# A layer-1 tile kept to its 60 different pairs and shared by two slots, with VectorE adding a part, and slots 1 to 4 reordered

## Chip, cores and metric

One core of one Trainium2 chip. The metric is the device time of one execution in microseconds (us), the median of several runs.

## What is computed

```python
e = stack([tbl_f[ids[:, f]] for f in range(24)], axis=1)          # 2048 x 24 x 16
x1 = einsum('bfd,bhd,fho->bod', e, e,  W0.reshape(24, 24, 64))    # layer 1
x2 = einsum('bfd,bhd,fho->bod', e, x1, W1.reshape(24, 64, 64))    # layer 2
x3 = einsum('bfd,bhd,fho->bod', e, x2, W2.reshape(24, 64, 64))    # layer 3
z = concatenate([x1.sum(2), x2.sum(2), x3.sum(2)], axis=1)        # 2048 x 192
h = relu(concatenate([z, dense_ctx], 1) @ W_top1 + b_top1)        # 512
h = relu(h @ W_top2 + b_top2)                                     # 256
y = h @ W_top3
```

All of it is float32. The batch has 2048 rows, 24 fields, 16 numbers a field.

## The kernel before

The batch is cut into 16 tiles of 128 rows, and each tile into two slots of 64 rows; a slot has 1024 columns (64 rows by 16), as two blocks of 512. There are 32 slots. The engines run lists of instructions written out by hand; `slot(q)` of each engine writes the part of slot q, and semaphores join them. `slot(q)` holds layer 2 and 3 of slot q, and layer 1 of slot p = q + 2.

GpSimd gathers rows of the tables (L259). ScalarE (ACT) and VectorE (DVE) split a tile into a rounded part and a rest (`split_hi`, L275; `split_lo`, L550). TensorE (PE) turns a tile (`turn`, L675), and ACT copies it in eight pieces to `x0p` (`copy_turned`, L284).

Layer 1. A product of two fields is had from squares: a matmul with `pair_sums` (`add_pairs`, L698) makes sums of two fields in PSUM, ACT squares them (`square`, L294), and a matmul with weights `w0` adds the squares up (`layer1`, L705). It goes in three tiles c = 0, 1, 2 of 120 sums; tile c holds for each field f the pairs with f + 5c to f + 5c + 4 (modulo 24). Tile 2 (distances 10 to 14) holds each of its 60 different pairs twice, at half weight. Each product of layer 1 is two matmuls on half the columns of the array each, for the two blocks; a float32 matmul has two passes in the trace. The result stands in `acc`, ACT copies it to `x1` (`copy_x1`, L307), and SP loads it spread out to `x1w` (`load_x1w`, L214, eight DMAs of 256 KB).

Layer 2. `spread_x0` (L684) spreads fields over 128 rows in one of two ring buffers of PSUM, DVE multiplies with `x1w` (`product`, L563, twelve of 128x1024 a slot, up to six ahead), and `contract` (L715) adds the twelve up in `acc`. Slot q uses `acc[q % 2]`, and x1 of slot q + 1 stands in the same bank:

```python
if q + 1 < SLOTS:
    pe.wait_ge(x1_copied, q + 2)
```

so slot q begins on PE when x1 of slot q + 1 has been copied out. Layer 3 follows one slot later: `copy_x2` (L319), `turn_x2` (L723), `copy_x2t` (L326), `gram_of` (L734, on quarters of the array), `copy_gram` (L341); every fourth slot `sum_group` (L745, on quarters too) sums four slots, with four ACT copies (`copy_out2`). In odd slots from 9 on parts of the top layers run on PE (L754 to L771).

A slot's order on PE: contractions 0, 1; spread; pair sums c = 0; turn_x2; contractions 2, 3; layer 1 c = 0; contractions 4, 5; spread; pair sums c = 1; a turn in odd slots (else gram); contractions 6, 7; in odd slots layer 1 c = 1; contractions 8, 9; spread; pair sums c = 2; in odd slots gram; contraction 10; in even slots layer 1 c = 1 and every fourth time `sum_group`; layer 1 c = 2; contraction 11. Slots 2 and 4 ("late") turn the tile whose pair sums they need, so these come later; slot 1 has an order of its own (`slot_one`).

## Time and profile before

| what | value |
|---|---|
| runs | 713.49 us median of 3 (713.27 to 717.31) |
| profiled execution | 714.26 us |
| its span, first to last instruction | 712.5 us |
| PE busy | 665.6 us (93%) |
| DVE busy | 503.0 us (71%) |
| ACT busy | 315.8 us (44%) |
| mean granted clock of PE | 0.997 |

The profile follows one execution. Engines are PE (matmuls), PEld (its weight loads), DVE, ACT, POOL (GpSimd) and SP (DMA issues); L705 is line 705 of the kernel. The timeline lists instructions in order of time, merged where they repeat, with the idle time ahead of them and what ended it. The chain is followed back from the last instruction to what released it at each step. A row's end includes the time in which a pipeline empties.

### The profile page before, as it was taken

How to read it: one execution, taken by the hardware profiler on the slowest of the kernel's cores; microseconds unless marked ns; L12 is line 12 of the kernel's file. 1: busy time of each engine (PE TensorE's matmuls, PEld its weight loads, DVE VectorE, ACT ScalarE, POOL GpSimd, SP SyncE). 2: the span in 40 equal slices, each digit the busy share in tenths (PEclk: the TensorE clock that was granted, in tenths of full speed). 3: DMA queues.
4: the chain of work that ended last, by engine and by line, in shares of the span. 5: the costliest groups of instructions: out<-in, count | busy, mean ns of one | idle time of the engine just before them, and what ended most of it. 6: DMA issues, size and time to landing. Idle time of an engine off the chain costs nothing.

```text
span 712.5 us, 11649 instructions
## 1 busy us (share of the span) xinstructions
PE 665.6 (93%) x4577; PEld 261.7 (37%) x4577; DVE 503.0 (71%) x491; ACT 315.8 (44%) x529; POOL 364.1 (51%) x388
## 2 busy tenths in 40 slices
PE   1278988989999999999999999999999999999998
PEld 0122223333334333343334333343333433343356
DVE  6047766867888568487888569487888569487950
ACT  1062535346545443545445453445545453444243
POOL 6777777777777775726666562726656000000000
PEclk9999999999999999999999999999999999999999
DMA  9006476747777647476676647477777637366600
GB/s 156 7 7 131 70 156 108 142 99 131 130 144 143 127 67 144 70 139 128 129 143 130 135 62 142 78 129 130 134 142 131 132 53 144 69 123 133 127 8 1
DMA packets 94083, 77.93 MB, mean 109 GB/s; under 512 B 53221, under 2 KB 62061, under 8 KB 94013
## 3 DMA queue, kind: packets, MB, share of 16 engines
q1 hardware_dynamic: 81741, 74.02, 55.4%
q0 software_dynamic: 12288, 3.17, 3.9%
q8 instruction: 36, 0.59, 0.3%
q14 instruction: 18, 0.15, 0.1%
HBM read 8.97 MB, written 3.15 MB: 17 GB/s over the span
## 4 chain that ended last, share of the span: by engine, by line
PE 87%; POOL 3%; ACT 3%; DVE 2%; issue 2%; DMA 1%; SPq 1%; ACTq 0%; DVEq 0%
PE acc L715 46%; PE acc L705 11%; PE ring L684 5%; PE misc L734 4%; PE misc L745 3%; PE ring L698 3%; PE ring L763 3%; POOL emb L259 3%; PE misc L675 2%; PE misc L723 2%; DVE prod L563 2%; PE ring L754 2%; PE ring L755 1%; PE ring L789 1%; SPq L214 1%
## 5 line engine op out<-in xcount | busy, mean ns | idle before, releaser
L563 DVE TENSOR_TENSOR prod<-ring,x1w 128x1024 f32<-128x1024 f32 x384 | 443.6, 1218 | 141.7 <-PE ring L684 112.6
L259 POOL DMA_INDIRECT emb<-in_table,idx x384 | 363.9, 948 | 185.7 <-issue 137.9
L715 PE MATMUL acc<-prod,w 128*64 128x512 f32 x1536 | 370.0, 604 | 4.8 <-DVE prod L563 2.5
L294 ACT ACTIVATE squares<-ring 120x1024 f32<-120x1024 f32 x89 | 91.0, 1025 | 190.2 <-PE ring L698 190.2
L715 PEld LDWEIGHTS acc<-prod,w 128*64 128x64 f32 x1536 | 97.0, 136 | 193.9 <-issue 140.8
L705 PE MATMUL acc<-squares,w 120*64 120x512 f32 x384 | 98.0, 596 | 0.3 <-ACT squares L294 0.2
L341 ACT ACTIVATE gram<-misc 128x400 f32<-128x400 f32 x64 | 53.4, 895 | 9.7 <-PE misc L734 9.6
L284 ACT ACTIVATE x0p<-misc 48x256 fp32r<-48x256 f32 x120 | 45.4, 379 | 15.3 <-PE misc L675 13.1
L684 PE MATMUL ring<-x0p,wide 48*128 48x512 f32 x192 | 47.9, 496 | 0.4 <-ACT x1w L312 0.4
L684 PEld LDWEIGHTS ring<-x0p,wide 48*128 48x128 f32 x192 | 17.9, 184 | 77.8 <-issue 72.2
L705 PEld LDWEIGHTS acc<-squares,w 120*64 120x64 f32 x384 | 26.4, 137 | 51.6 <-issue 44.6
L698 PE MATMUL ring<-x0p,pair_sums 48*120 48x512 f32 x178 | 35.8, 401 | 5.3 <-ACT x0p L284 2.8
L307 ACT ACTIVATE x<-acc 128x512 f32<-128x512 f32 x32 | 19.2, 599 | 36.6 <-PE acc L705 36.5
L568 DVE TENSOR_REDUCE sum<-x 128x32 f32<-128x512 f32 x32 | 34.0, 1062 | 0.0
L734 PE MATMUL misc<-diag,x2t 64*64 64x100 f32 x1024 | 29.4, 252 | 0.0
L734 PEld LDWEIGHTS misc<-diag,x2t 64*64 64x64 f32 x1024 | 23.1, 132 | 12.0 <-issue 12.0
L577 DVE TENSOR_TENSOR z<-z,odd_sums 64x256 f32<-64x256 f32 x8 | 3.4, 422 | 30.0 <-ACT odd_sums L362 30.0
L319 ACT ACTIVATE x<-acc 128x512 f32<-128x512 f32 x32 | 19.9, 621 | 9.8 <-PE acc L715 9.2
L745 PE MATMUL misc<-gram,w 64*64 64x128 f32 x768 | 22.8, 271 | 0.8 <-ACT gram L341 0.8
L745 PEld LDWEIGHTS misc<-gram,w 64*64 64x64 f32 x768 | 20.9, 133 | 6.9 <-issue 5.2
L326 ACT ACTIVATE x2t<-misc 128x512 f32<-128x512 f32 x32 | 19.0, 592 | 7.8 <-PE misc L723 7.8
L763 PE MATMUL ring<-h,wt 128*128 128x512 f32 x48 | 21.4, 599 | 0.0
(78 smaller groups left out, 294.6 us busy)
## 6 DMA issues: line engine op xcount, KB each, us to landing
x1w<-x SPq DMA_DIRECT2D x248, 256.0 KB
emb<-in_table,idx POOLq DMA_INDIRECT x384
x_rows<-emb_t SPq DMA_DIRECT2D x16, 192.0 KB, 2.4
diag<-x_rows SPq DMA_DIRECT2D x128, 24.0 KB
w<-in_w SPq DMA_DIRECT2D x3, 384.0 KB
wt<-in_wt SPq DMA_DIRECT2D x1, 512.0 KB
wt1a<-in_wt SPq DMA_DIRECT2D x1, 256.0 KB
idx<-in_ids SPq DMA_DIRECT2D x1, 180.0 KB, 3.6
```

Source lines behind the costliest of these rows:

```text
L259: nc.gpsimd.indirect_dma_start(out=emb[:, t % 2, f, :], out_offset=None, in_=x["tables"][f], in_offset=bass.IndirectOffsetOnAxis(ap=idx[:, ...
L284: last = nc.scalar.activation(cols.rearrange("p (g j e b) -> p e g j b", g=GC, e=2, b=CB)[:, odd], rows[:, r], copy)
L294: nc.scalar.activation(squares[:, c, :], sums.rearrange("p k c -> p (k c)"), ACT.Square)\
L341: nc.scalar.activation(gram[:, :, first:first + BB].rearrange("p f (g b r) -> p r g b f", r=2, b=CB)[:, part], misc[part][:, 0:G * CB * GF ...
L563: nc.vector.tensor_tensor(prod[:, (STEPS * q + s) % NZ, :], ring[n % 2].rearrange("p k c -> p (k c)"), x1w[:, q % 2, h, :], ALU.mult).then ...
L684: m = nc.tensor.matmul(ring[n % 2][:, k, :], wide[rows, f, :], x0p[rows, q // 2 % 2, q % 2, :], start=True, stop=True)
L698: m = nc.tensor.matmul(sums[0:ONE, k, :], pair_sums[rows, c, :], x0p[rows, p // 2 % 2, p % 2, :], start=True, stop=True)
L705: m = nc.tensor.matmul(x1_bank(p)[H * k:H * k + H, :], w0[:, c, :], squares[:, c, k * BLK:(k + 1) * BLK], start=c == 0, stop=c == 2)
L715: m = nc.tensor.matmul(acc[q % 2][H * k:H * k + H, :], w1[:, h * FGS + f, :], z[:, k * BLK:(k + 1) * BLK], start=s == 0, stop=s == STEPS - 1)
L734: m = nc.tensor.matmul(misc[part][H * k:H * k + H, g * width:(g + 1) * width], x2t[rows, g, k, :], diag[rows, q % 2, k * G + g, :, :], sta ...
L745: m = nc.tensor.matmul(misc[k][H * odd:H * odd + H, 0:GP * BB], w2[rows, f, :], gram[rows, 1 + f, :], start=c == 0, stop=c == FC - 1)
L763: m = nc.tensor.matmul(ring[b][:, m_, :], wt2[:, k, m_ * 128:(m_ + 1) * 128], h1[:, k, :], start=k == 0, stop=k == 3)
```

## The change

From slot p = 8 on (`PAIRED`), two slots of a tile share the third tile of layer 1. In the first of them (p even, made in slot q = p - 2) `add_third_pairs` makes the 60 different sums for both (first's in rows 0 to 59, second's in rows 64 to 123), ACT squares 128 rows at once, and `layer1_thirds` weights them with four matmuls on quarters of the array: the first's into its `acc`, the second's into the ring. ACT copies the second's part to `third` ahead of the first's x1. In the second slot layer 1 has two tiles, and DVE adds `third` to `acc` and writes `x1` (`add_third`) in place of ACT's copy. The weights `w0_pair` are folded by one matmul at the start, with `fold` and `third_sums` made by DVE. In slots 2 and 4 the first pair sums wait for four of the eight copies of the turned tile (`half_turned`), gram and layer 1 go ahead of contraction 10, and layer 1 ends ahead of contraction 11; in slot 4 `sum_group` comes last. In slot 1 the last products of layer 1 go ahead of contraction 5, and the split of tile 1 stands behind DVE's first product instead of its second.

```diff
 GP = 4
+PAIRED = 8
 GROUPS = SLOTS // GP
...
         own_part = sb("own_part", [ONE, 1])
+        fold = sb("fold", [ONE, 128])
+        w0_pair = sb("w0_pair", [128, H])
+        third_sums = sb("third_sums", [128, 2, 128], F32R)
+        third = sb("third", [128, BLK])
         mix = sb("mix", [ONE, 3, ONE])
...
             return acc[0 if p == 2 else (p + 1) % 2]
+
+        def squares_of(p, c):
+
+            if p < PAIRED:
+                return 3 * p + c + 1
+            return 3 * PAIRED + 5 * ((p - PAIRED) // 2) + 3 * (p % 2) + c + 1
+
+        def thirds_of(p):
+
+            return (p - PAIRED) // 2 + 1
...
                 act.wait_ge(turned, t + 1)
-                for odd in range(2):
-                    rows = pair[64 * odd:64 * odd + TURNED].rearrange("p k (j r g b) -> p r g (k j) b", r=4, g=GC, b=CB)
-                    for r in range(4):
+                for r in range(4):
+                    for odd in range(2):
+                        rows = pair[64 * odd:64 * odd + TURNED].rearrange("p k (j r g b) -> p r g (k j) b", r=4, g=GC, b=CB)
                         cols = x0p[64 * (r % 2):64 * (r % 2) + TURNED, t % 2, r // 2, :]
...
                                                     rows[:, r], copy)
+                    if r == 1:
+                        last.then_inc(half_turned, 1)
                 last.then_inc(turn_copied, 1)
...
-                act.wait_ge(sums_ready, 3 * p + c + 1)
+                act.wait_ge(sums_ready, squares_of(p, c))
                 if c == 0 and p > 0:
                     act.wait_ge(x1_ready, p)
-                sums = (pair if b is None else ring[b])[0:ONE]
-                nc.scalar.activation(squares[:, c, :], sums.rearrange("p k c -> p (k c)"), ACT.Square)\
+                height = 128 if c == 2 and p >= PAIRED else ONE
+                sums = (pair if b is None else ring[b])[0:height]
+                nc.scalar.activation(squares[0:height, c, :], sums.rearrange("p k c -> p (k c)"), ACT.Square)\
                     .then_inc(squared, 1)
...
                 nc.scalar.activation(x1[:, p % 2, :], x1_bank(p)[:, :], copy).then_inc(x1_copied, 1)
+
+            def copy_third(p, b):
+
+                act.wait_ge(x1_ready, p + 1)
+                if p > PAIRED:
+                    act.wait_ge(x1_copied, p)
+                nc.scalar.activation(third[:, :], ring[b][:, 0, :], copy).then_inc(third_copied, 1)
...
                     square(p, 1, n % 2)
+                    square(p, 2, n % 2)
                     copy_gram(q - 1, 0)
-                    square(p, 2, n % 2)
                     copy_gram(q - 1, 1)
                     copy_x1(p)
-                elif t is not None:
+                elif t is not None and p < PAIRED:
                     square(p, 2, n % 2)
...
                     copy_gram(q - 1, 1)
-                elif sums == "plain":
+                elif t is not None:
+                    copy_gram(q - 1, 0)
+                    copy_gram(q - 1, 1)
+                elif sums == "plain" and (p < PAIRED or p % 2 == 0):
                     square(p, 2, n % 2)
...
                     copy_out2(q // GP - 1)
-                if t is None and sums == "plain":
+                if sums == "plain" and p >= PAIRED and p % 2 == 0:
+                    copy_third(p, n % 2)
+                    copy_x1(p)
+                elif t is None and sums == "plain" and p < PAIRED:
                     copy_x1(p)
...
             act.wait_ge(w0_mixed, 1)
-            nc.scalar.activation(w0[:, 0, :], ring[0][0:ONE, 1, 0:H], copy).then_inc(w0_copied, 1)
+            nc.scalar.activation(w0[:, 0, :], ring[0][0:ONE, 1, 0:H], copy)
+            nc.scalar.activation(w0_pair[:, :], ring[1][:, 0, 0:H], copy, scale=0.5).then_inc(w0_copied, 1)
             act.wait_ge(gathered_most, 16 * MOST)
...
+            def add_third(p):
+
+                dve.wait_ge(third_copied, thirds_of(p))
+                dve.wait_ge(x1_ready, p + 1)
+                for h in range(HGS):
+                    dve.wait_ge(x1w_in[p % 2][h], loads_of(p - 2))
+                dve.wait_ge(x1_summed, p - 1)
+                nc.vector.tensor_tensor(x1[:, p % 2, :], x1_bank(p)[:, :], third[:, :], ALU.add).then_inc(x1_copied, 1)
+
             def sum_x1(p):
...
                         split_lo(t)
-                    if s == 1 and q == 1:
+                    if s == 0 and q == 1:
                         split_lo(1)
...
                         sum_x1(q + 1)
+                if q % 2 == 1 and PAIRED <= q + 2 < SLOTS:
+                    add_third(q + 2)
...
                         nc.vector.tensor_tensor(picked[:, k, :], field[:, 0:F], field[:, first:first + F], ALU.add)
+            nc.vector.memset(third_sums[:, :, :].bitcast(F32), 0.0).then_inc(pads_zeroed, 1)
+            dve.wait_ge(pads_zeroed, 6)
+            for j in range(2):
+                for k in range(2):
+                    first = 64 * j + F * k
+                    nc.vector.tensor_tensor(third_sums[:, j, first:first + F], field[:, 0:F],
+                                            field[:, 2 * SHC + k:2 * SHC + k + F], ALU.add)
+                first = 64 * j + 2 * F
+                nc.vector.tensor_tensor(third_sums[:, j, first:first + FC], field[:, 0:FC], field[:, FC:F], ALU.add)
+            shifted = ident[0:ONE, 0:ONE].rearrange("p (f k) -> p k f", k=SHC)
...
+                first = 64 * j + 2 * F
+                nc.vector.tensor_tensor(fold[:, first:first + FC], shifted[:, 2, 0:FC], shifted[:, 2, FC:F], ALU.add).then_inc(fold_done, 1)
             for f in range(FGS):
...
-                pe.wait_ge(squared, 3 * p + c + 1)
-                for k in range(2):
-                    m = nc.tensor.matmul(x1_bank(p)[H * k:H * k + H, :], w0[:, c, :], squares[:, c, k * BLK:(k + 1) * BLK],
-                                         start=c == 0, stop=c == 2)
-                if c == 2:
+                pe.wait_ge(squared, squares_of(p, c))
+                last = 1 if p >= PAIRED and p % 2 == 1 else 2
+                for k in range(2):
+                    m = nc.tensor.matmul(x1_bank(p)[H * k:H * k + H, :], w0[:, c, :], squares[0:ONE, c, k * BLK:(k + 1) * BLK],
+                                         start=c == 0, stop=c == last)
+                if c == last:
                     m.then_inc(x1_ready, 1)
+
+            def add_third_pairs(p, b):
+
+                for j in range(2):
+                    for k in range(2):
+                        rows = slice(64 * k, 64 * k + TURNED)
+                        m = nc.tensor.matmul(ring[b][:, k, :], third_sums[rows, j, :], x0p[rows, p // 2 % 2, j, :], start=j == 0, stop=j == 1)
+                m.then_inc(sums_ready, 1)
+
+            def layer1_thirds(p, b):
+
+                pe.wait_ge(squared, squares_of(p, 2))
+                for k in range(2):
+                    for j in range(2):
+                        rows = slice(64 * j, 64 * j + 64)
+                        out = x1_bank(p) if j == 0 else ring[b][:, 0, :]
+                        m = nc.tensor.matmul(out[H * k:H * k + H, :], w0_pair[rows, :], squares[rows, 2, k * BLK:(k + 1) * BLK],
+                                             start=j == 1, stop=True)
+                m.then_inc(x1_ready, 1)
...
                 nb = q // 8 - 1
+                first, second = plain and p >= PAIRED and p % 2 == 0, plain and p >= PAIRED and p % 2 == 1
+                second_before = q + 1 > PAIRED and q % 2 == 0
...
-                if q + 1 < SLOTS:
-                    pe.wait_ge(squared, 3 * (q + 1) + 3)
+                if q + 1 >= SLOTS or second_before:
+                    pe.wait_ge(multiplied, products_of(n - 1))
                 else:
-                    pe.wait_ge(multiplied, products_of(n - 1))
+                    pe.wait_ge(squared, squares_of(q + 1, 2))
+                    if q % 2 == 1 and q + 1 >= PAIRED:
+                        pe.wait_ge(third_copied, thirds_of(q + 1))
                 if q >= 1:
...
                 contract(q, 7)
-                if plain and t is not None:
+                if second or plain and t is not None:
                     layer1(p, 1)
...
                     pe.wait_ge(multiplied, products_of(n + 1))
-                    pe.wait_ge(turn_copied, t + 1)
+                    pe.wait_ge(half_turned, t)
                     add_pairs(p, 0, (n + 1) % 2)
...
                     spread_x0(n + 3)
-                if plain or late:
+                if first:
+                    pe.wait_ge(multiplied, products_of(n + 2))
+                    add_third_pairs(p, n % 2)
+                elif plain and not second or late:
                     pe.wait_ge(multiplied, products_of(n + 2))
...
                     gram_of(q - 1)
+                if late:
+                    layer1(p, 0)
+                    pe.wait_ge(squared, 3 * p + 2)
+                    add_pairs(p, 2, n % 2)
                 contract(q, 10)
-                if t is None:
-                    if plain:
-                        layer1(p, 1)
-                    if q >= GP and q % GP == 0:
-                        pe.wait_ge(gram_copied, 2 * q)
-                        sum_group(q // GP - 1)
-                    if plain:
-                        layer1(p, 2)
-                else:
-                    if plain:
-                        layer1(p, 2)
-                    if late:
-                        layer1(p, 0)
-                        pe.wait_ge(squared, 3 * p + 2)
-                        add_pairs(p, 2, n % 2)
-                        layer1(p, 1)
-                    if q >= GP and q % GP == 0:
-                        pe.wait_ge(gram_copied, 2 * q)
-                        sum_group(q // GP - 1)
+                if late or plain and t is None and not second:
+                    layer1(p, 1)
+                if t is None and q >= GP and q % GP == 0:
+                    pe.wait_ge(gram_copied, 2 * q)
+                    sum_group(q // GP - 1)
+                if first:
+                    layer1_thirds(p, n % 2)
+                elif late or plain and not second:
+                    layer1(p, 2)
                 contract(q, 11)
-                if late:
-                    layer1(p, 2)
+                if late and q >= GP:
+                    pe.wait_ge(gram_copied, 2 * q)
+                    sum_group(q // GP - 1)
...
                 contract(1, 4)
+                pe.wait_ge(squared, 7)
+                add_pairs(2, 2, None)
                 pe.wait_ge(x2_copied, 1)
                 layer1(2, 0)
-                add_pairs(2, 2, None)
+                pe.wait_ge(squared, 8)
+                spread_x0(5)
+                layer1(2, 1)
+                layer1(2, 2)
                 contract(1, 5)
-                layer1(2, 1)
-                spread_x0(5)
-                layer1(2, 2)
                 turn_x2(0)
...
                 m = nc.tensor.matmul(ring[0][0:ONE, 1, 0:H], mix[:, c, :], w0a[:, c, :], start=c == 0, stop=c == 2)
+            pe.wait_ge(fold_done, 2)
+            m = nc.tensor.matmul(ring[1][:, 0, 0:H], fold[:, :], w0a[:, 2, :], start=True, stop=True)
             m.then_inc(w0_mixed, 1)
```

PE, from the last spread of slot 12 (a first slot with a `sum_group`) into slot 13 (a second slot), before:

```order
L684 MATMUL ring<-x0p,wide 128x512 x2
L698 MATMUL ring<-x0p,pair_sums 120x512 x2
L715 MATMUL acc<-prod,w 64x512 x2
L705 MATMUL acc<-squares,w 64x512 x2
L745 MATMUL misc<-gram,w 64x128 x48
L705 MATMUL acc<-squares,w 64x512 x2
L715 MATMUL acc<-prod,w 64x512 x6
L684 MATMUL ring<-x0p,wide 128x512 x2
L698 MATMUL ring<-x0p,pair_sums 120x512 x2
L723 MATMUL misc<-ident,x 128x128 x4
L715 MATMUL acc<-prod,w 64x512 x4
L705 MATMUL acc<-squares,w 64x512 x2
```

and after:

```order
L750 MATMUL ring<-x0p,wide 128x512 x2
L782 MATMUL ring<-x0p,third_sums 128x512 x4
L801 MATMUL acc<-prod,w 64x512 x2
L772 MATMUL acc<-squares,w 64x512 x2
L831 MATMUL misc<-gram,w 64x128 x48
L792 MATMUL acc<-squares,w_pair 64x512
L792 MATMUL ring<-squares,w_pair 64x512
L792 MATMUL acc<-squares,w_pair 64x512
L792 MATMUL ring<-squares,w_pair 64x512
L801 MATMUL acc<-prod,w 64x512 x6
L750 MATMUL ring<-x0p,wide 128x512 x2
L764 MATMUL ring<-x0p,pair_sums 120x512 x2
```

The four matmuls of the weighting with `w_pair` stand where two of `layer1` stood, and the pair sums ahead of them are four.

PE, the rest of slot 13, from its turn on, before:

```order
L675 MATMUL misc<-ident,parts 128x128 x8
L715 MATMUL acc<-prod,w 64x512 x4
L705 MATMUL acc<-squares,w 64x512 x2
L715 MATMUL acc<-prod,w 64x512 x4
L684 MATMUL ring<-x0p,wide 128x512 x2
L698 MATMUL ring<-x0p,pair_sums 120x512 x2
L734 MATMUL misc<-diag,x2t 64x100 x16
L715 MATMUL acc<-prod,w 64x512 x2
L705 MATMUL acc<-squares,w 64x512 x2
L715 MATMUL acc<-prod,w 64x512 x6
```

and after:

```order
L741 MATMUL misc<-ident,parts 128x128 x8
L801 MATMUL acc<-prod,w 64x512 x4
L772 MATMUL acc<-squares,w 64x512 x2
L801 MATMUL acc<-prod,w 64x512 x4
L750 MATMUL ring<-x0p,wide 128x512 x2
L820 MATMUL misc<-diag,x2t 64x100 x16
L801 MATMUL acc<-prod,w 64x512 x8
```

The pair sums behind the spread and the product of layer 1 ahead of contraction 11 are gone.

ACT, slot 12 from its last square on, before:

```order
L294 ACTIVATE squares<-ring 120x1024
L351 ACTIVATE z<-gram 64x4x32 x2
L361 ACTIVATE z<-misc 64x4x32
L362 ACTIVATE odd_sums<-misc 64x128
L361 ACTIVATE z<-misc 64x4x32
L362 ACTIVATE odd_sums<-misc 64x128
L307 ACTIVATE x<-acc 128x512
L319 ACTIVATE x<-acc 128x512
```

and after:

```order
L316 ACTIVATE squares<-ring 128x1024
L380 ACTIVATE z<-gram 64x4x32 x2
L390 ACTIVATE z<-misc 64x4x32
L391 ACTIVATE odd_sums<-misc 64x128
L390 ACTIVATE z<-misc 64x4x32
L391 ACTIVATE odd_sums<-misc 64x128
L336 ACTIVATE third<-ring 128x512
L329 ACTIVATE x<-acc 128x512
L348 ACTIVATE x<-acc 128x512
```

The copy to `third` stands ahead of x1's copy, which slot 13 of PE waits for.

PE, slot 2, from its first pair sums to its end and the start of slot 3, before:

```order
L698 MATMUL ring<-x0p,pair_sums 120x512 x2
L715 MATMUL acc<-prod,w 64x512 x4
L684 MATMUL ring<-x0p,wide 128x512 x2
L698 MATMUL ring<-x0p,pair_sums 120x512 x2
L734 MATMUL misc<-diag,x2t 64x100 x16
L715 MATMUL acc<-prod,w 64x512 x2
L705 MATMUL acc<-squares,w 64x512 x2
L698 MATMUL ring<-x0p,pair_sums 120x512 x2
L705 MATMUL acc<-squares,w 64x512 x2
L715 MATMUL acc<-prod,w 64x512 x2
L705 MATMUL acc<-squares,w 64x512 x2
L715 MATMUL acc<-prod,w 64x512 x4
```

and after:

```order
L764 MATMUL ring<-x0p,pair_sums 120x512 x2
L801 MATMUL acc<-prod,w 64x512 x4
L750 MATMUL ring<-x0p,wide 128x512 x2
L764 MATMUL ring<-x0p,pair_sums 120x512 x2
L820 MATMUL misc<-diag,x2t 64x100 x16
L772 MATMUL acc<-squares,w 64x512 x2
L764 MATMUL ring<-x0p,pair_sums 120x512 x2
L801 MATMUL acc<-prod,w 64x512 x2
L772 MATMUL acc<-squares,w 64x512 x4
L801 MATMUL acc<-prod,w 64x512 x6
```

Layer 1's first product and the last pair sums now stand ahead of contraction 10, and contraction 11 (the first two of the last row's) behind all of layer 1.

## Rows read from the trace of the kernel before

**Rows 1.** The page, the chain that ended last, shares of the span by engine
```profile
PE 87%; POOL 3%; ACT 3%; DVE 2%; issue 2%; DMA 1%; SPq 1%; ACTq 0%; DVEq 0%
```

**Rows 2.** Timeline of PE: start us, us, line, operation, tiles, count [idle before, releaser]
```profile
30.53 6.49 PE L974 MATMUL acc<-w,ident 128*128 128x512 f32 x8 [15.74 <-DMA emb<-in_table,idx]
...
69.79 1.18 PE L675 MATMUL misc<-ident,parts 128*128 128x128 f32 x8 [1.86 <-DVE parts L550]
...
99.72 4.65 PE L715 MATMUL acc<-prod,w 128*64 128x512 f32 x12 [2.17 <-DVE prod L563]
...
109.27 0.49 PE L698 MATMUL ring<-x0p,pair_sums 48*120 48x512 f32 x2 [1.42 <-ACT x0p L284]
...
111.89 0.40 PE L698 MATMUL ring<-x0p,pair_sums 48*120 48x512 f32 x2
...
118.86 1.94 PE L715 MATMUL acc<-prod,w 128*64 128x512 f32 x8 [0.70 <-ACT x L307]
...
149.67 0.40 PE L698 MATMUL ring<-x0p,pair_sums 48*120 48x512 f32 x2
...
155.05 2.85 PE L745 MATMUL misc<-gram,w 64*64 64x128 f32 x96 [0.85 <-ACT gram L341]
...
160.47 1.94 PE L715 MATMUL acc<-prod,w 128*64 128x512 f32 x8 [0.70 <-ACT x L307]
```

**Rows 3.** Windows: stretch, us; busy us (count) of five engines; clock, DMA, GB/s
```profile
101.00:103.00 2.00, 2.00 (x6) 0.48 (x6) 2.00 (x3) 0.00 (x0) 1.70 (x2) 0.52 0.90 142
103.00:105.00 2.00, 2.00 (x8) 0.46 (x5) 2.00 (x3) 0.00 (x0) 1.39 (x3) 0.63 0.77 180
```

**Rows 4.** Chain in order of time, ends of slots 12 and 13: start us, us
```profile
317.38 2.78 PE misc L745 x96
...
322.03 0.00 issue
...
335.89 0.43 PE ring L684 x2
336.32 0.23 PE ring L698 x2
336.55 0.85 PE misc L734 x32
337.40 1.01 PE acc L715 x4
338.41 0.86 PE acc L705 x4
```

**Rows 5.** Timeline of ACT, slots 1, 2 and 12
```profile
81.62 0.60 ACT L307 ACTIVATE x<-acc 128x512 f32<-128x512 f32 x1 [2.29 <-PE acc L705]
...
106.01 3.11 ACT L284 ACTIVATE x0p<-misc 48x256 fp32r<-48x256 f32 x8 [7.70 <-PE misc L675]
...
118.21 0.60 ACT L307 ACTIVATE x<-acc 128x512 f32<-128x512 f32 x1 [0.95 <-PE acc L705]
118.70 0.59 ACT L319 ACTIVATE x<-acc 128x512 f32<-128x512 f32 x1
...
321.38 0.60 ACT L307 ACTIVATE x<-acc 128x512 f32<-128x512 f32 x1
```

**Rows 6.** Waits of PE's weight loads, 130 to 600 us: total, times, longest
```profile
PEld acc L715 <- ACT x L307: 19.0, 24, 1.6
```

**Rows 7.** Timeline of DVE, slots 2, 4 and 13
```profile
98.44 3.49 DVE L563 TENSOR_TENSOR prod<-ring,x1w 128x1024 f32<-128x1024 f32 x3 [2.02 <-DMA x1w<-x]
...
105.83 4.61 DVE L563 TENSOR_TENSOR prod<-ring,x1w 128x1024 f32<-128x1024 f32 x4
...
144.41 4.60 DVE L563 TENSOR_TENSOR prod<-ring,x1w 128x1024 f32<-128x1024 f32 x4
...
336.46 4.62 DVE L563 TENSOR_TENSOR prod<-ring,x1w 128x1024 f32<-128x1024 f32 x4 [1.63 <-PE ring L684]
```

**Rows 8.** The page, costliest groups: passes of 512 columns on the whole array
```profile
L763 PE MATMUL ring<-h,wt 128*128 128x512 f32 x48 | 21.4, 599 | 0.0
```

14 lines of the change are left out of this document (11 added, 3 removed).

## Prediction

> **What bounds the kernel now.** I read the chain of work that ended last first: TensorE (PE) holds 87% of it, and no other engine over 3% [rows 1]. So the question of every edit is what it takes from PE's row of work, and where PE then waits. Next I read PE's timeline for its idle times, and the other engines only around those. From slot 5 on PE stands still hardly anywhere; before, there are waits to see: 1.86 us ahead of the turn of tile 1, 2.17 us in slot 2 for products, 1.42 us in slot 2 and again in slot 4 for ScalarE's (ACT's) eight copies of a turned tile, 0.70 us for the copy of x1 behind slots 2 and 4, and 0.85 us ahead of the sum of a group [rows 2]. Behind the 2.17 us the granted clock is 0.52 and 0.63 in two stretches of 2 us (1.2 GHz instead of 2.4 for part of them) [rows 3]: 0.48 and 0.37 of 2 us, 1.7 us of PE's work lost. The row of 1.42 us stands for two of its kind, in slots 2 and 4. Of the paired slots the end of a slot matters: at 322.03 slot 13 begins [rows 4] when the copy of x1, 321.38 to 321.98 [rows 5], has just ended, and 24 times from 130 to 600 us a weight load of PE waited for that copy [rows 6]. It costs PE next to nothing now, as the last product of the slot runs meanwhile, but there is nothing to spare: what is put ahead of this copy shows in full.
>
> **The profiled execution** took 714.26 us (span 712.5 and 1.8 around it), 0.77 above the median of 713.49. I make the sum as a difference and take it from the median.
>
> **Part 1, the paired slots** (12 pairs: first slots 6, 8, ... 28, second slots 7, ... 29).
>
> Removed from the second slot: one group of pair sums, 0.23, and one product of layer 1, 0.86 [rows 4]: 1.09 us. Both lie in PE's own row. Their ACT work (a square and a copy of x1) lay beside PE. Behind them nothing else is late: VectorE (DVE) stands idle 1.63 us ahead of its next four products [rows 7], and the new sum on DVE, 128x512 where a product of 128x1024 takes about 1.2, should take 0.6 to 0.7 and fits in there. Its inputs are in time by the order: the product of layer 1 that it waits for comes behind product 7 of the slot, the sum behind product 11. Queued behind it on DVE are the next slot's products, which wait for PE's spread anyway; SP's eight loads of x1 of a second slot can start earlier than now, those of a first slot 0.49 later (below); DVE's wait of 1.63 ends with PE, not with a load, so they have time to spare. 12 x 1.09 = 13.1 us gone.
>
> Added to the first slot: the pair sums of the third tile are four matmuls instead of two, 0.23 more. The weighting is four matmuls on quarters of the array (64 rows by 64 columns) instead of two on halves. No row has quarters with 512 columns, so bounds: a lone pass of 512 columns takes 21.4 / 48 = 0.45 [rows 8]; a product of layer 1 has four passes in 0.86, so two run side by side. The sum of a group has 96 passes of 128 columns on quarters; at a quarter of 0.43 each they would take 10.3 in a row, and took 2.78 [rows 4], so 3.7 side by side. From above: two wide, eight passes are 1.72; from below: four wide, 0.86. I take 0.86, as the sum of a group is the nearest row. A change of the array's division costs 0.15 (a product behind quarters 1.01 instead of 0.86 [rows 4]); ahead of the four matmuls it is paid in the six first slots in which no sum of a group runs before them. Behind them it is hidden by the wait that follows:
>
> ACT now copies the second's part out of the ring ahead of x1. Two such copies in a row begin 0.49 apart (118.21, 118.70 [rows 5]). As x1's copy had nothing to spare, slot q+1 begins 0.49 later. In the six slots with a sum of a group ACT's copies of that sum end at the same time as now, so there it is 0.49 too. PE's new wait for that copy, ahead of the spread two contractions on, is over by then. Per first slot: 0.23 + 0.15 + 0.49 = 0.87 without a sum of a group, 0.72 with one; 6 x 0.87 + 6 x 0.72 = 9.5 us given back.
>
> What is late next: at the start of a first slot PE's pair sums wait for the fourth product. It is ready at 336.46 + 4.62 = 341.08. PE without the 0.23 and the 0.86 gets there at 336.32 + 0.85 + 1.01 + 3 x 0.86 + 0.43 = 341.19, less some 0.1, as a row of the chain ends only when PE has drained [rows 4, 7]: about level, and I put 0.1 on each of 11 slots, 1.1 us. Part 1: -13.1 + 9.5 + 1.1 = -2.5 us.
>
> The Trainium skill, TensorEngine Tiling (Array Packing), Tiling Modes, says that a change of the tiling mode drains TensorE. The 0.15 above is this case's number for it. By the rule alone each of the 12 groups of quarters would pay on its way out as well, 12 x 0.15 = 1.8 more, and part 1 would be -0.7. Here PE waits for the copy at that place, so I leave it out of the sum; it is part of rival (d).
>
> **Part 2, slots 1 to 4.** The split of tile 1 comes one product earlier on DVE, 1.13 (4.62 for four less 3.49 for three [rows 7]), so the turn starts at 68.66 instead of 69.79 [rows 2]. What PE keeps of that lies between 0 and 1.13, as DVE's products of slot 1 wait for loads too, which come no sooner; I take 0.8. Contraction 5 then moves behind the last product of layer 1, 0.86: x1 of slot 2, copied from 81.62 now [rows 5], is copied 1.7 earlier, from 79.9 (0.9 to 2.0). The load of slot 2's operand starts with that copy, and DVE's fourth product there starts when it lands: at 98.44 now, with the DMA as releaser [rows 7], at 96.7 then. From there DVE runs without a gap; its last four products, 105.83 to 110.44 [rows 7], end at 108.7.
>
> PE comes to that point later today, for three reasons that go: half the clock behind the wait, the turn after it, and the 1.42 for all eight copies (they end at 106.01 + 3.11 = 109.12 [rows 5]; the change waits for four). The second pair sums of slot 2, at 111.89 now [rows 2], then wait for DVE alone and start at 108.75: 3.1 gained. Behind them PE has pair sums 0.23, gram 0.85, layer 1 1.01, pair sums again with a change of division 0.43, a contraction 1.01, two products 1.72 and the last contraction 0.86, 6.1 in all, under which the last copy of x1 is hidden. Slot 3 begins at 114.9 instead of 118.86: -4.0 us.
>
> Slot 4 likewise: the wait of 1.42 goes, but the next pair sums, at 149.67, wait for DVE's products that end at 144.41 + 4.60 = 149.01 [rows 2, 7], so only 0.6 is kept there. Then 6.1, and the sum of a group (2.85), now last, so that 0.85 and 0.70 go: slot 5 begins at 158.1 instead of 160.47 [rows 2]: -2.4 us. Part 2: -6.4 us.
>
> **Part 3, ahead of slot 0.** DVE has 18 small operations more, PE one small matmul, ACT one copy. No row shows them; at a tenth of the 1.2 of a product each they are an estimated 2 us. PE waits 15.74 us for gathered rows before it warms up at 30.53 [rows 2]; that hides them, and without it they would cost those 2. I take 0.
>
> **Sum**: -2.5 - 6.4 = -8.9 us, so 713.49 - 8.9 = 704.6 us.
>
> **The rivals.** (a) *Slot 2 pays back.* PE still idles in slot 2 for the load: 2.17 less the 1.7 by which it lands sooner, plus the 0.9 by which PE is there sooner, some 1.4 us. If half the clock is granted behind it once more, the turn there is late again and 1.7 us of PE's work goes [rows 3]; a load that lands no sooner costs the same 1.7. Either way: 706.3. For it speaks that today's fall came behind such a wait; against it that the wait is to be a third shorter, and that PE's next contractions come 1.7 sooner.
>
> (b) *The quarters don't run four wide.* Eight passes two wide are 0.86 more per pair, 12 x 0.86 = 10.3 us, all on PE and ahead of the copies: 704.6 + 10.3 = 714.9, slower than before. It decides from 0.74 a pair on, where the 8.9 is eaten. For it: only streams of 100 and 128 columns run on quarters here. Against it: those 3.7 side by side [rows 4].
>
> (c) *The added copy costs nothing*, if PE had work to put there: the 12 x 0.49 = 5.9 go, 698.7. Against it: the order has the copy of x1 behind it, and PE's next instruction waits for both.
>
> The Trainium skill, TensorEngine Tiling (Array Packing), Performance Considerations, warns that tiling speeds up TensorE but not the emptying of PSUM, which may become the bottleneck. Rows 5 agree: the two copies of 0.6 are what the next slot waits for. By that rule (c) is out.
>
> (d) *Part 1 doesn't do what it says*: the first slots lose all that the second ones gain. The drain on the way out of the quarters showing in full is 1.8 of the 2.5, other waits of PE in the first slots the rest; only part 2 stays, 713.49 - 6.4 = 707.1. For it: the gain is a small difference of 13.1 and 10.6. Against it: what the drain delays is hidden by a longer wait.
>
> **How the numbers follow.** The forecast has 0.52 (702.5 to 706.5: 0.12 either way in each of the 12 pairs, and 0.5 in part 2), (a) 0.18, (d) 0.14, (b) 0.12, (c) 0.04. A measurement of this kernel tells about 1% (7.1 us, so below 706.4) from no change. Faster: 0.48 of the forecast, (c), and 0.08 of (a), which lies at that bound: 0.60. Slower by over 1% needs quarters one after another (3 x 0.86 a pair, 31 us, less 8.9): 0.04 of (b). Within 1%: the rest, 0.36. The range 701.5 to 708.5 holds the forecast, (a) and (d) with what each may be off, and leaves out (b) and (c).
>
> **What would show it.** In the profile after: eight passes of the new weighting in 0.9 to 1.1 us (1.8: (b)); PE idle 0.3 to 0.7 us ahead of each second slot with ACT's copy as the releaser, 12 times, some 6 us in all (none: (c)); DVE's new sum inside an idle time, no wait behind it; second slots about 1.1 shorter, first slots 0.7 to 0.9 longer; x1 of slot 2 copied at about 80, slot 3 from about 115, slot 5 from about 154 (158.1 less slot 3's 4.0); no stretch at half the clock near 100 us (one: (a)). The forecast is wrong if a second slot isn't shorter, or if slot 2's products come no sooner.

## The result, and the profile after

The changed kernel takes 709.16 us (median of 7 runs, 708.36 to 711.04), the kernel before, run beside it, 715.34 (7 runs, 713.27 to 717.31): ratio 0.9915, 95% interval 0.9896 to 0.9934. The prediction of 704.6 was 4.6 us too low, and the time lies 0.7 above its range. The profiled execution took 709.16 us with a span of 707.3, which is 5.2 under the span of before.

The chain that ended last, by engine, and the costliest PE group (busy, mean ns, idle ahead of it and most of its releaser) on the page after:

```profile
PE 81%; DVE 5%; ACT 4%; issue 3%; POOL 3%; DMA 2%; SPq 1%; ACTq 0%; DVEq 0%
...
L801 PE MATMUL acc<-prod,w 128*64 128x512 f32 x1536 | 368.2, 602 | 7.2 <-ACT x L329 4.2
```

PE still holds the chain, but 87% [rows 1] has become 81%, with 5% on DVE and 4% on ACT. PE's busy time fell by much less, from 665.6 to 660.8 us; for the rest, the chain now passes over new waits. The second line has the largest of them: 4.2 us ahead of contractions (L801, was L715) for the copy of x1 (L329, was L307). PE's timeline has the places, in the order of rows 2:

```profile
41.08 4.49 PE L772 MATMUL acc<-squares,w 120*64 120x512 f32 x12
...
57.65 5.37 PE L801 MATMUL acc<-prod,w 128*64 128x512 f32 x24 [0.74 <-issue]
...
70.07 1.18 PE L741 MATMUL misc<-ident,parts 128*128 128x128 f32 x8 [0.72 <-DVE parts L586]
...
74.98 1.08 PE L801 MATMUL acc<-prod,w 128*64 128x512 f32 x4 [0.43 <-DVE prod L599]
...
99.49 3.34 PE L801 MATMUL acc<-prod,w 128*64 128x512 f32 x12 [1.29 <-DVE prod L599]
...
110.25 0.50 PE L764 MATMUL ring<-x0p,pair_sums 48*120 48x512 f32 x2 [0.76 <-DVE prod L599]
...
155.71 1.94 PE L801 MATMUL acc<-prod,w 128*64 128x512 f32 x8
...
317.85 0.65 PE L801 MATMUL acc<-prod,w 128*64 128x512 f32 x2 [0.49 <-ACT x L329]
...
331.63 0.49 PE L750 MATMUL ring<-x0p,wide 48*128 48x512 f32 x2
332.06 0.92 PE L820 MATMUL misc<-diag,x2t 64*64 64x100 f32 x32
...
336.49 0.50 PE L750 MATMUL ring<-x0p,wide 48*128 48x512 f32 x2
337.03 0.50 PE L764 MATMUL ring<-x0p,pair_sums 48*120 48x512 f32 x2
337.46 0.66 PE L809 MATMUL misc<-ident,x 128*128 128x128 f32 x4
338.05 1.94 PE L801 MATMUL acc<-prod,w 128*64 128x512 f32 x8
...
350.34 0.64 PE L792 MATMUL acc<-squares,w_pair 64*64 64x512 f32 x1
...
350.37 0.64 PE L792 MATMUL ring<-squares,w_pair 64*64 64x512 f32 x1
350.82 0.59 PE L792 MATMUL acc<-squares,w_pair 64*64 64x512 f32 x1
...
351.36 1.08 PE L801 MATMUL acc<-prod,w 128*64 128x512 f32 x4
352.64 1.94 PE L801 MATMUL acc<-prod,w 128*64 128x512 f32 x8 [0.20 <-ACT x L329]
...
667.73 4.17 PE L801 MATMUL acc<-prod,w 128*64 128x512 f32 x16
```

What is to be seen, from the top. Slot 0 begins at 57.65, 1.40 later than before. The wait ahead of tile 1's turn fell from 1.86 to 0.72 (the split comes sooner), but a wait for products stands at 74.98. In slot 2 the wait of 2.17 is 1.29; the 1.42 for eight copies, ahead of the first pair sums, is gone, and 0.76 for products stands ahead of the second (110.25). Slot 5 begins at 155.71 without a wait. At the end of a first slot PE waits 0.49 (317.85) or shows 0.20 (352.64) for the copy of x1. The new weighting (L792) runs four passes wide: four begin between 350.34 and 350.37, the next four from 350.82. At 336.49 a first slot begins its spread, and 0.54 later its pair sums; where nothing waits it is 0.33 or 0.34. ACT's and DVE's timelines at these places:

```profile
316.72 0.60 ACT L336 ACTIVATE third<-ring 128x512 f32<-128x512 f32 x1
317.21 0.59 ACT L329 ACTIVATE x<-acc 128x512 f32<-128x512 f32 x1
```

```profile
73.70 3.48 DVE L599 TENSOR_TENSOR prod<-ring,x1w 128x1024 f32<-128x1024 f32 x3 [1.43 <-DMA x1w<-x]
...
330.57 0.68 DVE L609 TENSOR_TENSOR x<-acc,third 128x512 f32<-128x512 f32 x1
332.27 4.62 DVE L599 TENSOR_TENSOR prod<-ring,x1w 128x1024 f32<-128x1024 f32 x4 [1.03 <-PE ring L750]
...
653.83 9.14 DVE L599 TENSOR_TENSOR prod<-ring,x1w 128x1024 f32<-128x1024 f32 x8 [0.77 <-PE ring L750]
662.89 1.09 DVE L613 TENSOR_REDUCE sum<-x 128x32 f32<-128x512 f32 x1
663.90 6.86 DVE L599 TENSOR_TENSOR prod<-ring,x1w 128x1024 f32<-128x1024 f32 x6
```

The copy of the second's part begins 0.49 ahead of x1's (316.72, 317.21). DVE's new sum (0.68) lies in an idle time, as forecast. DVE's next four products end at 332.27 + 4.62 = 336.89, and the pair sums that need the fourth begin at 337.03. From 653.83 on DVE has no gap: in slot 30 it is the bound, and PE's 16 passes at 667.73 take 4.17 where others take 3.65. Windows of PE's granted clock, in the columns of rows 3:

```profile
41.00:43.00 2.00, 2.00 (x10) 0.70 (x10) 0.00 (x0) 1.44 (x2) 1.70 (x2) 0.73 0.08 8
43.00:45.00 2.00, 2.00 (x8) 0.37 (x4) 0.00 (x0) 0.00 (x0) 1.39 (x3) 0.50 0.07 4
...
101.00:103.00 2.00, 1.95 (x10) 0.38 (x6) 2.00 (x3) 0.00 (x0) 1.64 (x2) 1.00 0.92 133
103.00:105.00 2.00, 2.00 (x14) 1.26 (x14) 2.00 (x3) 0.58 (x2) 1.39 (x3) 1.00 0.84 173
```

The half clock near 101 us is gone; one stands near 43 us instead, under layer 1 ahead of slot 0, whose 12 passes at 41.08 take 4.49. In PE's timeline of before they take 2.80:

```profile
41.38 2.80 PE L705 MATMUL acc<-squares,w 120*64 120x512 f32 x12
```

### The profile page after: what moved, and what is told of

Same layout as the page of the kernel before. It is cut to its first block, busy times and chain, and to the rows that moved or that the text cites. A ratio compares the mean times of both kernels' runs of the same rounds, so it can differ in the third digit from the quotient of the medians.

```text
span 707.3 us, 11695 instructions
## 1 busy us (share of the span) xinstructions
PE 660.8 (93%) x4579; PEld 259.7 (37%) x4579; DVE 511.8 (72%) x521; ACT 302.8 (43%) x518; POOL 364.0 (51%) x388
## 4 chain that ended last, share of the span: by engine, by line
PE 81%; DVE 5%; ACT 4%; issue 3%; POOL 3%; DMA 2%; SPq 1%; ACTq 0%; DVEq 0%
PE acc L801 41%; PE acc L772 9%; PE ring L750 5%; DVE prod L599 4%; PE misc L820 4%; PE misc L831 3%; PE ring L849 3%; POOL emb L278 3%; PE ring L764 3%; PE misc L809 2%; PE misc L741 2%; PE ring L840 2%; DMA x1w<-x 2%; PE ring L841 1%; SPq L233 1%
## 5 line engine op out<-in xcount | busy, mean ns | idle before, releaser
L801 PE MATMUL acc<-prod,w 128*64 128x512 f32 x1536 | 368.2, 602 | 7.2 <-ACT x L329 4.2
L801 PEld LDWEIGHTS acc<-prod,w 128*64 128x64 f32 x1536 | 96.6, 136 | 200.2 <-issue 143.3
L316 ACT ACTIVATE squares<-ring 120x1024 f32<-120x1024 f32 (+1 forms) x77 | 78.7, 1024 | 179.4 <-PE ring L764 145.6
L772 PE MATMUL acc<-squares,w 120*64 120x512 f32 x288 | 75.3, 609 | 0.3 <-ACT squares L316 0.2
L370 ACT ACTIVATE gram<-misc 128x400 f32<-128x400 f32 x64 | 51.2, 906 | 38.0 <-PE misc L820 38.0
L772 PEld LDWEIGHTS acc<-squares,w 120*64 120x64 f32 x288 | 20.3, 139 | 40.2 <-issue 36.6
L764 PE MATMUL ring<-x0p,pair_sums 48*120 48x512 f32 x130 | 27.6, 421 | 4.2 <-DVE x0p L720 1.4
L348 ACT ACTIVATE x<-acc 128x512 f32<-128x512 f32 x32 | 19.3, 602 | 16.8 <-PE acc L801 16.8
L809 PE MATMUL misc<-ident,x 128*128 128x128 f32 x128 | 20.9, 286 | 0.3 <-ACT x L348 0.3
```

Of the source, the lines that this page charges most:

```text
L316: nc.scalar.activation(squares[0:height, c, :], sums.rearrange("p k c -> p (k c)"), ACT.Square)\
L370: nc.scalar.activation(gram[:, :, first:first + BB].rearrange("p f (g b r) -> p r g b f", r=2, b=CB)[:, part], misc[part][:, 0:G * CB * GF ...
L764: m = nc.tensor.matmul(sums[0:ONE, k, :], pair_sums[rows, c, :], x0p[rows, p // 2 % 2, p % 2, :], start=True, stop=True)
L772: m = nc.tensor.matmul(x1_bank(p)[H * k:H * k + H, :], w0[:, c, :], squares[0:ONE, c, k * BLK:(k + 1) * BLK], start=c == 0, stop=c == last)
L801: m = nc.tensor.matmul(acc[q % 2][H * k:H * k + H, :], w1[:, h * FGS + f, :], z[:, k * BLK:(k + 1) * BLK], start=s == 0, stop=s == STEPS - 1)
```

## The experiments

All kernels ran beside the kernel before. A slot's start is the start of PE's row with its first contraction; its length is the distance to the next start. All times in us; "low clock" is where windows show half the clock, the last 3 us of the span left out.

| kernel | ratio, 95% | span | slot 0 starts | slots 0+1 | slot 2 | slot 4 | slots 6 to 29 | slot 30 | low clock |
|---|---|---|---|---|---|---|---|---|---|
| before | 1 | 712.5 | 56.25 | 36.94 | 25.67 | 24.79 | 482.2 | 13.90 | 101 |
| before, again | one run | 712.8 | 57.40 | 36.94 | 24.89 | 24.81 | 482.1 | 13.90 | 53, 101 |
| after | 0.9915 [0.9896, 0.9934] | 707.3 | 57.65 | 36.29 | 22.51 | 22.46 | 481.4 | 14.39 | 42 |
| slots 1 to 4 alone | 0.9910 [0.9894, 0.9926] | 707.4 | 57.06 | 36.68 | 22.60 | 22.46 | 482.0 | 13.89 | 41 |
| pairs alone | 0.9989 [0.9975, 1.0003] | 714.2 | 57.33 | 38.61 | 25.13 | 24.81 | 481.2 | 14.39 | 41, 72, 103 |
| x1 first | 0.9829 [0.9809, 0.9848] | 702.5 | 57.78 | 37.28 | 22.03 | 22.45 | 475.9 | 14.38 | 53 |
| spread early | 0.9891 [0.9872, 0.9910] | 705.3 | 56.35 | 37.04 | 22.28 | 22.47 | 480.6 | 13.83 | none |
| both of these | 0.9835 [0.9813, 0.9858] | 700.5 | 56.67 | 37.11 | 22.47 | 22.45 | 475.2 | 13.85 | none |
| slot 1 alone | 0.9963 [0.9948, 0.9979] | 713.7 | 55.84 | 41.18 | 23.18 | 24.81 | 482.1 | 13.90 | 76 |
| slot 1 alone, again | one run | 711.8 | 57.18 | 37.57 | 23.59 | 24.79 | 482.0 | 13.89 | 41 |
| slots 2 and 4 alone | 0.9934 [0.9910, 0.9958] | 707.8 | 55.81 | 37.12 | 23.62 | 22.46 | 482.1 | 13.90 | 100 |
| turn first | 0.9866 [0.9850, 0.9883] | 700.5 | 57.14 | 36.78 | 22.12 | 22.47 | 474.9 | 14.39 | 41 |
| all three | 0.9855 [0.9838, 0.9871] | 700.9 | 57.38 | 36.81 | 22.18 | 22.45 | 475.6 | 13.84 | 42 |

**Slots 1 to 4 alone.** The kernel before with part 2 of the change: the split at `s == 0`, `half_turned`, the orders of slot 1 and of the late slots as in the diff of the change, and nothing else of it.

> The kernel before with part 2 alone: slots 1 to 4 in the new order, every slot from 6 on as before, and no set-up added ahead of slot 0. In the profile after, slot 2 is 3.2 us and slot 4 2.3 us shorter, but slot 0 starts 1.4 later and slot 2 0.75 later, in place of 0.85 earlier. Theory: that loss comes with part 1's work ahead of slot 0 (and the half clock seen there at 41.9 to 45.3 us). Then here slot 0 starts near 56.3, slot 3 near 114.9 and slot 5 near 154.2, and the span is about 706.2 (6.3 under the 712.5 of before). Rival: the reorder itself makes slot 1 longer. Then slot 0 starts at 56.3 all the same, but slot 3 near 116.0 and slot 5 near 155.5, and the span is about 707.5. If the half clock of before near 101 us comes back in slot 2, some 1.7 more in either.

Measured: 708.97 us, span 707.4, as good as the whole change. Slot 0 starts at 57.06 with none of part 1's set-up, and PE's timeline of this kernel has the same slow row:

```profile
40.49 4.49 PE L708 MATMUL acc<-squares,w 120*64 120x512 f32 x12
```

Both theories are wrong on the start: the late start is a stretch of half clock that this kernel meets too. From slot 0 to slot 5 it is 98.55 here (97.9 by the theory, 99.2 by the rival), 98.06 after and 104.22 before, so part 2 yields 5.7 by itself, as much as the whole change.

**Pairs alone.** The kernel after with the old order of slots 1 to 4.

> The kernel after with slots 1 to 4 in the old order: part 1 alone, set-up included. Theory (from the profile after): the pairs from slot 6 to 29 give 0.85 us in all and slot 30 takes 0.5 of it back, so from the start of slot 5 on the gain is 0.35 us (from there to the end of the contractions), and with the start up to 1.4 us later the span is 712.2 to 713.6, no faster than before. Rival (the prediction's part 1): the tie at the start of a first slot is worth 0.1, the pairs give 2.5 us, span near 710.0. On the start: if the added set-up brings the half clock ahead of slot 0, it shows here as well, with slot 0 near 57.6.

Measured: 715.02 us, ratio not to be told from 1. The slots 6 to 29 give 0.97 against the profile of before and slot 30 takes 0.49, as the theory has it; the 2.5 of the prediction are not there. The span is above the expected, because this profile has three stretches of half clock (the second makes slots 0 and 1 1.67 longer than before), as the windows show:

```profile
41.00:43.00 2.00, 2.00 (x8) 0.61 (x6) 0.00 (x0) 1.11 (x2) 1.70 (x2) 0.60 0.07 8
...
73.00:75.00 2.00, 2.00 (x8) 0.29 (x4) 0.63 (x1) 1.94 (x6) 1.39 (x3) 0.50 0.62 174
103.00:105.00 2.00, 2.00 (x6) 0.48 (x6) 2.00 (x4) 0.00 (x0) 1.39 (x3) 0.50 0.90 100
```

**x1 first.** ACT's two copies exchanged:

```diff
-                    copy_third(p, n % 2)
                     copy_x1(p)
+                    copy_third(p, n % 2)
```

> The kernel after with ACT's two last copies of a first slot exchanged: x1 is copied first, the second's part behind it. Theory: PE's idle time ahead of a second slot (0.49 us in the six pairs with a sum of a group, 0.20 in the other six in the profile after) is that copy's price; it goes and nothing takes its place, as PE asks for the second's part only two contractions on. Six times 0.49 and six times 0.20 to 0.49 is 4.1 to 5.9 us: span 701.4 to 703.2 (after: 707.3). Rival: PE is only early and then waits for DVE's products, which a slot's length feeds: the idle time moves to the pair sums of the next slot, and the span falls by under 2 us, 705.3 or more. Second rival: the copy of the second's part is then late for PE's spread two contractions on, and each slot gets 0.2 to 0.5 back there: 705 or more as well.

Measured: 703.69 us, span 702.5. The first slots are some 0.48 shorter with a sum of a group and 0.38 without, and the second slots behind the latter 0.05 or 0.06: 5.5 us in all over the slots 6 to 29. The theory holds, in the upper half of its bounds, and both rivals fall: the 0.20 that a row showed in slots without a sum was not all that the copy cost there, since a row's end holds PE's draining too. ACT's and PE's timelines:

```profile
316.03 0.60 ACT L329 ACTIVATE x<-acc 128x512 f32<-128x512 f32 x1
316.52 0.60 ACT L336 ACTIVATE third<-ring 128x512 f32<-128x512 f32 x1
```

```profile
315.60 2.59 PE L801 MATMUL acc<-prod,w 128*64 128x512 f32 x10
```

The passes at 315.60 run from the last contractions of slot 12 into slot 13 without the idle 0.49.

**Spread early.** In the second slots without a top layer:

```diff
                 contract(q, 8)
+                early = second and not top_a and not top_b
+                if early:
+                    pe.wait_ge(squared, squares_of(p, 1))
+                    spread_x0(n + 3)
                 contract(q, 9)
...
-                if q + 1 < SLOTS:
+                if q + 1 < SLOTS and not early:
                     spread_x0(n + 3)
```

> The kernel after, with the spread that feeds DVE's next four products put one contraction earlier in the second slots 7, 13, 15, 21, 23 and 29; the other second slots stay as they are. Theory: the pair sums at the start of a first slot wait some 0.27 us for DVE's fourth product (the tie that the prediction put at 0.1). Behind the six changed slots DVE starts 0.86 sooner and that wait goes: first slots 8, 14, 16, 22 and 24 start their pair sums 0.2 to 0.3 sooner after their spread and are that much shorter, slots 10, 12, 18, 20, 26 and 28 are as after; 1.2 to 1.8 us in all with slot 30, span 705.5 to 706.1 (after: 707.3). Rival: the 0.27 is PE's own (a change of the array's division, a drain) and no wait for DVE: nothing changes, 707.3, in the changed slots either. Second rival: the earlier spread takes the place of work that covered ACT's square, and PE waits there instead: as long or longer than after.

Measured: the first slots 8, 14, 16, 22 and 24 are 0.29 to 0.31 shorter, the other first slots as after (within 0.02), and slot 30 0.56. Five of the changed second slots are 0.15 longer each (slot 29 is not), so 1.3 us remain, 0.75 up to slot 29 and 0.56 in slot 30; the other 0.7 of the span lies ahead of slot 6, in a profile that has no stretch of half clock. The first theory holds, and the 0.30 is DVE's lateness. PE's timeline has the same place as after's 336.49, and DVE's the products of slot 30:

```profile
335.76 0.50 PE L750 MATMUL ring<-x0p,wide 48*128 48x512 f32 x2
336.10 0.40 PE L764 MATMUL ring<-x0p,pair_sums 48*120 48x512 f32 x2
336.43 0.65 PE L809 MATMUL misc<-ident,x 128*128 128x128 f32 x4
337.01 1.94 PE L801 MATMUL acc<-prod,w 128*64 128x512 f32 x8
```

```profile
656.33 4.62 DVE L599 TENSOR_TENSOR prod<-ring,x1w 128x1024 f32<-128x1024 f32 x4 [0.22 <-PE ring L750]
```

The pair sums follow 0.34 behind the spread instead of 0.54, and the turn 0.33 behind them instead of 0.43. In slot 30 DVE has a gap again, so that it isn't the bound there.

**Both of these.** The two edits together.

> The kernel after with both: x1 copied ahead of the second's part, and the earlier spread in slots 7, 13, 15, 21, 23 and 29. Measured apart, the first took 5.47 us off the slots 6 to 29, the second 0.75 there and 0.56 in slot 30. Theory: they lie at different ends of a first slot and add: 6.8 us off the span of after, 700.5 with a stretch of half clock at the start as there, 699.5 without; a median near 702. Rival: with first slots shorter DVE is late elsewhere and the two share one reserve: the span stays at that of the first alone, 701.9 to 702.5 us, and the median near 703.7.

Measured: 702.76 us, span 700.5 with no stretch of half clock. Over the slots 6 to 29 6.1 us came off after's time (expected 6.2), and 0.54 in slot 30: they add. The span is 1.0 above the 699.5 expected without a stretch, and all of that lies ahead of slot 6: it starts at 173.87, hardly sooner than the 174.04 of after with its stretch. By the medians this isn't to be told from the exchange alone (both intervals overlap); by the slots it is the better of the two. On the page the idle time ahead of contractions is now

```profile
L801 PE MATMUL acc<-prod,w 128*64 128x512 f32 x1536 | 367.6, 602 | 3.7 <-DVE prod L599 2.7
```

with the copy of x1 no longer the main releaser.

**Slot 1 alone, and slots 2 and 4 alone.** Part 2 in two halves: the split at `s == 0` with the order of `slot_one`, and `half_turned` with the order of the late slots.

> The kernel before with slot 1's part alone: tile 1 split one product earlier, and slot 1's pair sums, spread and layer 1 ahead of contraction 5. Slots 2 and 4 as before. Theory: the start of slot 2 gains nothing, as DVE's products of slot 1 wait for loads that come no sooner (0.2 later to 0.2 earlier than before, relative to the start of slot 0), and slot 2 gains only what the earlier copy of x1 takes off its wait of 2.17, about 0.4 to 0.9, because ACT's eight copies still set its second half. Span about 711.6 to 712.3 where before has 712.5, with equal stretches of half clock. Rival (the prediction's term): 0.8 us kept in slot 1, slot 2 starting that much sooner. A third reading: the sooner operand ends the half clock near 101 us as well, and 1.7 goes in slot 2 at once.

> The kernel before with the new order of slots 2 and 4 alone (the wait for four of the eight copies, the third pair sums ahead of contraction 10, the sum of a group last); slot 1 as before. Slot 4 does not depend on slot 1's part, so it is 2.3 us shorter in every theory. Theory A: slot 2's gain needs slot 1's part too, since the operand of slot 2 lands at 98.4 as before; then DVE's products set the second pair sums, and slot 2 is 1.4 to 2.0 shorter instead of 3.2. Span near 708.2 to 708.8 with stretches as in the profile before. Theory B: slot 2's own order gives nearly all: slot 2 is 2.8 to 3.2 shorter, span near 707.

The first profile of slot 1 alone has half the clock from 76.3 us on in slot 1, which makes slots 0 and 1 4.2 longer and says nothing of the term. A second profile of the same kernel:

> Slot 1's part alone once more, for a profile without the two stretches of half clock that fell into slot 1 (76.3 to 83.1 us) in its first one. Theory: slots 0 and 1 together last 36.3 to 37.3 us, as in every kernel with that part and no stretch there (36.94 in before): nothing of the 0.8 us is kept. Slot 2 is then 1.0 to 1.7 us shorter than the 24.9 to 25.7 of before, by the earlier operand. Rival: 36.1 or less (the prediction's 0.8 kept), or slot 2 no shorter.

```profile
69.61 1.18 PE L675 MATMUL misc<-ident,parts 128*128 128x128 f32 x8 [0.73 <-DVE parts L550]
75.80 1.08 PE L715 MATMUL acc<-prod,w 128*64 128x512 f32 x4 [1.72 <-DVE prod L563]
```

The wait ahead of the turn is 1.13 shorter, and 1.72 of waiting for the fourth product follow; slots 0 and 1 last 37.57, a little beyond the expected 36.3 to 37.3, and nothing of the 0.8 is kept. Slot 2 is 1.3 shorter than in the second profile of before and 2.1 than in the first. Neither profile of slot 1 alone has half the clock in slot 2, where both profiles of before have it, as the third reading of the first expectation had it; so these numbers hold the earlier operand and the clock together.

Slots 2 and 4 alone: slot 2 is 2.05 shorter than in the first profile of before, 1.27 than in the second, slot 4 2.33; the wait in slot 2 is 2.71 there, with half the clock behind it. The number is nearer to theory A, but the stretch of half clock is in it. Either part alone brings about two thirds of slot 2's gain, and both together the whole (3.07 with slots 1 to 4 alone, against the first profile of before). By the medians the two parts add: 0.9963 and 0.9934 apart, 0.9910 together.

**The kernel before, again.**

> The kernel before itself, for a second profile: its runs show mean clocks of 0.992 to 0.998, the profile shown 0.997. Theory: stretches of half clock of 3.4 us each come and go from run to run in the old order, up to three of them (ahead of slot 0 near 41, in slot 1 near 72, in slot 2 near 102 us), as in the profile of part 1 alone; the changed kernel, which shows one or none, meets fewer of them. Then a run at 0.992 or 0.993 shows three, slot 0 starts near 57.6 instead of 56.25, and the span is about 714.4. Rival: the stretch ahead of slot 0 comes only in changed kernels; then none is seen there, at whatever clock.

Measured: 714.57 us at a mean clock of 0.995, two stretches, one of them ahead of slot 0:

```profile
53.00:55.00 2.00, 2.00 (x6) 0.48 (x6) 0.83 (x1) 1.02 (x1) 1.58 (x2) 0.50 0.09 8
...
101.00:103.00 2.00, 2.00 (x8) 0.68 (x6) 2.00 (x3) 0.00 (x0) 1.65 (x2) 0.50 0.88 97
```

The rival falls: a stretch ahead of slot 0 comes without the change. There are two and not three in this run, whose clock is above the 0.992 or 0.993 that the theory spoke of.

**Turn first, and all three.** If PE stands 0.30 for DVE there, other work can fill it: in first slots `turn_x2(q - 1)`, with its waits, goes ahead of `add_pairs(p, 0, n % 2)`. Once with the exchange of copies (turn first), once with the early spread as well.

> The kernel after with x1 copied ahead of the second's part, and in every first slot the turn of x2 (four small transposes, 0.66 us of PE) ahead of the pair sums instead of behind them. No earlier spread. Theory: PE stands 0.30 us ahead of those pair sums for DVE's fourth product in the 11 first slots from 8 on; the turn, which needs nothing of DVE, fills that time, so slots 8 to 28 (first ones) are 0.30 shorter each than with the copies exchanged alone (17.60 to 17.30, 20.40 to 20.10): 3.3 us, span 699.2 where that kernel has 702.5. Rival: the turn's own input, the copy of x2, or the squares that the pair sums feed come late instead, and the idle time moves to the turn or to the next spread: under 1 us, 701.5 or more.

> The turn of x2 ahead of the pair sums on top of both earlier edits (copies exchanged, earlier spread in six second slots). Theory: the six first slots behind a slot without the earlier spread (10, 12, 18, 20, 26, 28) still hold the 0.30 tie and lose it: 1.8 us, span 698.7 from 700.5; in the other first slots the tie is gone already and nothing changes, so the 0.15 that the earlier spread costs in each of its six slots stays, and against the kernel with the turn alone the pairs are 0.9 longer, slot 30 0.54 shorter. Rival: as there, the idle time only moves; 700 or more.

Measured: 704.20 and 703.07 us. The first slots from 8 on are 0.09 to 0.13 shorter than with the exchange alone, not 0.30 (1.0 us over the slots 6 to 29); with the early spread the slots that had lost the tie already got 0.18 or 0.19 longer by the turn's place. Neither theory named this. The 1.0 is of the slots alone: the median of turn first is no better than that of the exchange (704.20 against 703.69). PE's timeline, turn first:

```profile
334.17 0.49 PE L750 MATMUL ring<-x0p,wide 48*128 48x512 f32 x2
334.59 0.66 PE L809 MATMUL misc<-ident,x 128*128 128x128 f32 x4
335.18 0.49 PE L764 MATMUL ring<-x0p,pair_sums 48*120 48x512 f32 x2
335.60 1.94 PE L801 MATMUL acc<-prod,w 128*64 128x512 f32 x8
```

No row has an idle time, yet from spread to contraction it takes 1.43; with the early spread and the old order 1.25 (335.76 to 337.01), and after 1.56. So the turn fills the wait, and the order itself costs PE 0.18. The rows show where: two matmuls of 48 rows that stand by themselves take 0.42 or 0.43 to the next start (spread and pair sums here, and after's spread at 331.63), but next to each other the two groups take 0.67 (335.76 to 336.43 with the early spread). What in PE makes the difference stays open.

## Why the prediction missed

**Where the 4.6 us went.** 0.8 of it is the base: the profiled run of before took 714.26, the sum was taken from 713.49. The sum was -8.9; the contractions of the profiled run end 5.1 earlier, which is 3.8 less. By stretches of that run: the start of slot 0 +1.4 (forecast 0), slots 0 to 4 -6.2 (forecast -6.4), slots 6 to 29 -0.8 (forecast -2.5), slot 30 +0.5 (forecast 0).

**Part 1: a term mis-sized, a place not seen.** Its large terms held. A second slot is 1.10 shorter (forecast 1.09). A first slot without the tie is 0.89 longer without a sum of a group (slot 6: 17.72 for 16.83; forecast 0.87) and 0.67 with one (slots 16 and 24 with the early spread: 20.58 and 20.59 for 19.92 and 19.91; forecast 0.72). The quarters run four wide, DVE's sum is hidden. The term that failed is the tie: "about level, and I put 0.1 on each of 11 slots". It is 0.30, shown by the early spread, 3.3 us in place of 1.1. The sum had put the fourth product and PE at one time within 0.1, and so they are: in the rows after the product ends at 336.89, 0.07 behind the 336.82 (336.49 and 0.33) at which PE would be there. But from the product's end to the pair sums (337.03) it is 0.14 more, and the turn stands 0.10 later behind them than where nothing waits. The prediction priced the lateness alone, not these two. With 0.30 the terms give -13.2 + 5.3 + 4.0 + 3.3 = -0.6, measured -0.8. Slot 30 is the same lateness: DVE starts its products behind PE's late spread in slot 29, has eight to do without a gap, then a sum and more, and with the earlier spread the 0.5 is gone. The prediction asked there only whether DVE's new sum fits in, not when the next products begin.

**Part 2: its sizes right in slots 2 and 4, a term of 0.8 that isn't there in the mean.** Slot 4 gave 2.33 (forecast 2.4, though the printed terms, 149.01 + 6.1 + 2.85 = 157.96, make 2.5). Slot 2 is 3.2 shorter after, by the causes named: the wait for eight copies and the half clock there are gone, and DVE's products decide. The weak term is "I take 0.8" of the 1.13 that the split brings. Slot 0 is 1.12 shorter in all nine profiles with that part (13.53 for 14.65). But slot 1 then waits for the fourth product, whose operand comes by DMA (DVE's row at 73.70): 0.43 to 1.72 in the eight of these profiles that have no half clock in slot 1. Slots 0 and 1 last 36.94 in both profiles of before, and 36.29 to 37.57, 36.9 in the mean, in those eight. In the profile of after 0.65 happened to be kept, so the term is no large part of its 3.8. The prediction named this wait and chose the wrong end of its bounds for most profiles. x1 of slot 2 was copied at 81.50, not near 80; counted from the start of slot 0 this is 1.52 sooner than before (forecast 1.7).

**Part 3: 0 was right for the work, not for the run.** From layer 1's row ahead of slot 0 (41.08 after, 41.38 before) to the start of slot 0 it is 14.9 us in the five profiles with no half clock ahead of slot 0, 16.6 in the six with a stretch near 41 us and 16.2 in the two with one near 53, with and without the set-up. So the stretch cost 1.7 in the profile of after, and PE had come to that row 0.3 sooner: together the 1.4. That row begins at 40.58 to 41.79 in the seven profiles with the set-up and at 40.49 to 41.38 in the six without, 41.16 and 40.93 in the mean; whether the set-up costs these 0.2 can't be told from this.

**The rivals.** (a) isn't what happened: no low clock near 101 us after. (b) falls by the rows at 350.34 and 350.82. (c) falls as it stood, and comes true by the exchange of copies: the added copy cost 5.5 of the forecast 5.9, and the exchange gives that back. By the Trainium skill, TensorEngine Tiling (Array Packing), Performance Considerations, the copy out of PSUM may become the bottleneck of a tiled product. The 0.48 and 0.38 of a first slot agree. What counted was the order of the two copies, though, so the prediction's step from there to "(c) is out" did not hold. Rows 5 did not show it either: of their two copies the second is of x2, and only x1's is what the next slot waits for. (d) is nearest: part 1 gave 0.35 net, and 707.1 is the nearest of the five times, though 2 us under the median. Its "other waits of PE in the first slots" are the tie; a drain on the way out is small against that. Some of it may show where the copy no longer covers it: slot 6 of the exchange is 0.51 longer than before where pair sums and way in make 0.38. The Trainium skill, TensorEngine Tiling (Array Packing), Tiling Modes, says that changing the mode drains TensorE; by that rule the other 0.13 would be the way out. No run here has it alone.

**The base.** The runs of before have mean clocks from 0.992 to 0.998: in one set of 17 runs eleven at 0.992 or 0.993 took 715.7 to 716.9 us, three at 0.997 or 0.998 took 713.6 to 714.2. The 713.49 that the sum was taken from is such a time with little lost; the median of more runs is near 715.3. The new order of slots 1 to 4 loses less: 3 of 37 runs of the seven kernels with all of part 2 are below 0.997, but 24 of 36 of before (in three sets) and 7 of 12 with the pairs alone. With this goes that the medians differ by 6.2 us and the two profiled spans, with one such stretch each in the slots or ahead of them, by 5.2. What in the order keeps the clock up is not shown by an edit of its own, but the thirteen profiles say what PE did before the clock fell in slots 0 to 2. Behind each of the five waits of 1.99 to 2.71 us it fell to half: four times in slot 2 with slot 1's old order (before, twice; the pairs alone; slots 2 and 4 alone) and once in slot 1 (slot 1 alone). Behind the wait of 1.85 or 1.86 ahead of tile 1's turn it fell in one of four profiles, and behind the shorter ones, up to 1.72, in none. In the seven kernels with all of part 2 the wait in slot 2 is 1.11 to 1.67, and that ahead of the turn 0.72 or 0.73. PE's rows behind such waits in the second profile of before, the first of slot 1 alone, and slots 2 and 4 alone:

```profile
100.32 4.49 PE L715 MATMUL acc<-prod,w 128*64 128x512 f32 x12 [1.99 <-DVE prod L563]
...
74.97 1.08 PE L715 MATMUL acc<-prod,w 128*64 128x512 f32 x4 [2.23 <-DVE prod L563]
...
99.61 4.49 PE L718 MATMUL acc<-prod,w 128*64 128x512 f32 x12 [2.71 <-DVE prod L566]
```

## What to carry to other kernels

Ahead of a slot's gate, put the copy that the gate waits for first: exchanging two copies of 0.6 us gave 5.5 us here, where the pairs with the other order gave 0.35. Where a sum finds two engines level, don't book the tie at nearly nothing: here a level finish cost 0.30 each time, and starting the late engine's input one step sooner took it away, for 0.15 in the slot ahead. A wait shortened on one engine is worth something only if the next thing that it waits for comes sooner too; ask that of the DMA first.

## What the runs showed of the hardware

The stretch of half clock ahead of slot 0 comes and goes between profiles of kernels with the same instructions and the same waits just ahead of it (1.38 and 0.88 us), and moves slot 0 by 1.3 or 1.7 us. In slots 0 to 2 it stood behind all five waits of 1.99 us and more, and 12 passes behind one took 4.49 instead of 2.8 us. One order of PE's rows against another, with no idle time in either, differs by 0.18 us (1.43 and 1.25): four transposes between a spread and pair sums of 48 rows instead of behind them.
